# Layer 1 attention: one head's first key tile in two float32r parts, and the experts' rows added in one VectorE operation

### Which function is being tuned?

```python
x = x + tanh(g_ffn[0]) * L0_ffn(layernorm(x))        # the experts' rows, each with its weight
def L1_xattn(query, kv_source, w_q, w_k, w_v, w_o):
    q = (query @ w_q.T).reshape(B, T_q, 16, 16)
    k = (kv_source @ w_k.T).reshape(B, T_kv, 16, 16)
    v = (kv_source @ w_v.T).reshape(B, T_kv, 16, 16)
    attn = softmax(einsum('bqhd,bkhd->bhqk', q, k) * 16 ** -0.5, axis=-1)
    return einsum('bhqk,bkhd->bqhd', attn, v).reshape(B, T_q, 256) @ w_o.T
x = x + tanh(g_xattn[1]) * L1_xattn(layernorm(x), ctx_1024, ...)
```

### Which lines change?

The first head (`odd` 0) of a step takes its first key tile in a high part (`first_high`, a ScalarE copy) and a low part (`first_low`, a GpSimd subtraction) in two float32r products; the second head stays float32, and now comes first. `hi_act` and `lo_pool` count four tiles a step instead of three. The experts' rows are multiplied and added by one VectorE operation per tile; GpSimd's two operations and the semaphore `weighed` are gone. The additions for batch b + 2 move to steps 3 and 4 of a batch; those of batches 0 and 1 stand in VectorE's order before the loop.

```diff
+        pT0 = [sb("pT0_hi", [P, S], F32R), sb("pT0_lo", [P, S], F32R)]
...
-            def add_experts(b, t):
-                if t == 0:
-                    pool.wait_ge(x_load, max(16 * b + 16, 48))
-                    pool.wait_ge(fetch_done, 16 * TB * (b + 1))
-                k = TB * b + t
-                g.tensor_tensor(y[:, t], y[:, t], route_w[:, k:k + 1].to_broadcast([P, D]), ALU.mult).then_inc(weighed, 1)
-                pool.wait_ge(weighed, k + 1)
-                g.tensor_tensor(x[:, b % 4, t], x[:, b % 4, t], y[:, t], ALU.add).then_inc(x2_done, 1)
...
             def prob_low(n, kt):
-                pool.wait_ge(hi_act, 3 * n + kt)
+                pool.wait_ge(hi_act, KT1 * n + kt + 1)
...
+            def first_low(n):
+                pool.wait_ge(hi_act, KT1 * n + 1)
+                g.tensor_tensor(pT0[1][:], prob[:, 0, 0], pT0[0][:].bitcast(F32), ALU.subtract).then_inc(lo_pool, 1)
...
+                first_low(n)
                 prob_low(n, 1)
                 if soon and s < 2:
                     fetch(b + 2, 2 * s)
@@
                     fetch(b + 2, 2 * s + 1)
                 prob_low(n, 3)
-                if soon and s in (2, 3, 4):
-                    for t in ((0, 1), (2,), (3,))[s - 2]:
-                        add_experts(b + 2, t)
@@ scalar
             def exp(n, kt):
                 act.wait_ge(s_full, KT1 * n + kt + 1)
                 if n and kt:
-                    act.wait_ge(lo_pool, 3 * n - 3 + kt)
+                    act.wait_ge(lo_pool, KT1 * n - KT1 + kt + 1)
...
+            def first_high(n):
+                if n:
+                    act.wait_ge(first_done, n)
+                act.wait_ge(exp_done, KT1 * n + 1)
+                a(pT0[0][:], prob[:, 0, 0], ACT.Copy).then_inc(hi_act, 1)
...
+                first_high(n)
                 exp(n, 1)
@@ vector
+            def add_experts(b, t):
+                if t == 0:
+                    dve.wait_ge(x_load, max(16 * b + 16, 48))
+                    dve.wait_ge(fetch_done, 16 * TB * (b + 1))
+                k = TB * b + t
+                ve.scalar_tensor_tensor(x[:, b % 4, t], y[:, t], route_w[:, k:k + 1], x[:, b % 4, t], ALU.mult, ALU.add).then_inc(x2_done, 1)
...
             turn_low("ctx", 1, 0)
+            for t in range(TB):
+                add_experts(0, t)
             measure(0)
...
             for qt in range(TB):
                 maximum(2, qt)
+            for t in range(TB):
+                add_experts(1, t)
             measure(1)
...
                     maximum(n + AHEAD, 2)
+                if s in (3, 4) and soon:
+                    add_experts(b + 2, 2 * s - 6)
+                    add_experts(b + 2, 2 * s - 5)
@@ tensor, first_values
                 pe.wait_ge(exp_done, KT1 * n + 1)
-                for odd in range(2):
-                    last = t_.matmul(ps_v[0:VW, n % 2], window(n, 0, odd).bitcast(F32), prob[:, 0, odd], start=odd == 0, stop=False)
+                t_.matmul(ps_v[0:VW, n % 2], window(n, 0, 1).bitcast(F32), prob[:, 0, 1], start=True, stop=False)
+                pe.wait_ge(lo_pool, KT1 * n + 1)
+                for part in range(2):
+                    last = t_.matmul(ps_v[0:VW, n % 2], window(n, 0, 0), pT0[part][:], start=False, stop=False)
                 last.then_inc(first_done, 1)
...
             def values(n, kt):
-                pe.wait_ge(lo_pool, 3 * n + kt)
+                pe.wait_ge(lo_pool, KT1 * n + kt + 1)
```

More of the change, by code:

```diff
@@ L1287, in layer1_attention @@
         hi_act, lo_pool, first_done = sem("hi_act"), sem("lo_pool"), sem("first_done")
-        weighed, negated = sem("weighed"), sem("negated")
+        negated = sem("negated")
         values_done, o_copied, fin_step = sem("values_done"), sem("o_copied"), sem("fin_step")
@@ L1467, in _ @@
             pool.wait_ge(rstd_ready, 1)
-            for t in range(TB):
-                add_experts(0, t)
             inverse_std(0)
@@ L1472, in _ @@
                 fetch(1, t)
-            for t in range(TB):
-                add_experts(1, t)
             inverse_std(1)
```

### Where does the old version spend its time?

The page is one execution under the profiler, slowest core; times in us unless marked ns, Lnnn a source line. Parts: engine busy times, 40 slices in busy tenths (PEclk is TensorE's granted clock), DMA queues, the critical chain, the costliest instruction groups (busy, mean ns, idle before and its releaser), DMA issues. The chain is left out here.

```text
span 3558.4 us, 48917 instructions
## 1 busy us (share of the span) xinstructions
PE 3069.9 (86%) x18332; PEld 2490.9 (70%) x18332; DVE 2186.4 (61%) x3570; ACT 1806.1 (51%) x2811; POOL 1367.3 (38%) x1016
## 2 busy tenths in 40 slices
PE   4999999999999999999548838999999754999995
PEld 3878788787878878787438834545554454999985
DVE  4766766666676666665526637777777361566655
ACT  3555555555555555554124416888888611455541
POOL 2111111010111111110143326777777527299985
PEclk9999999999999999999569968999999956999997
DMA  7100000010100000000245452333333023177753
GB/s 228 37 9 30 13 27 13 10 30 7 33 10 30 10 27 13 8 18 1 74 146 186 157 160 77 108 110 114 107 96 93 29 90 143 59 232 229 234 172 118
DMA packets 216247, 292.61 MB, mean 82 GB/s; under 512 B 19555, under 2 KB 158978, under 8 KB 216032
## 3 DMA queue, kind: packets, MB, share of 16 engines
q1 hardware_dynamic: 205536, 260.79, 23.5%
q0 software_dynamic: 10496, 28.92, 2.4%
HBM read 208.06 MB, written 81.53 MB: 81 GB/s over the span
## 5 line engine op out<-in xcount | busy, mean ns | idle before, releaser
L295 POOL TENSOR_TENSOR a_w_stage<-a_w_stage,a_consts 128x256 f32<-128x256 f32 x64 | 39.8, 622 | 1352.0 <-PE a_scores L36 1159.9
L1462 POOL TENSOR_TENSOR c_pT_lo<-c_prob,c_pT_hi 128x1024 fp32r<-128x1024 f32 x192 | 455.5, 2380 | 145.9 <-ACT c_pT_hi L1544 141.4
L377 ACT ACTIVATE a_prob<-a_scores,a_neg_max 128x1024 f32<-128x1024 f32 x256 | 285.1, 1114 | 440.3 <-DVE a_neg_max L485 439.9
L485 DVE TENSOR_REDUCE a_neg_max<-a_scores 128x1 f32<-128x1024 f32 x256 | 310.6, 1213 | 217.6 <-PE a_scores L36 215.8
L1652 DVE TENSOR_REDUCE c_neg_max<-c_max 128x2 f32<-128x1024 f32 x248 | 302.4, 1219 | 82.5 <-PE c_max L1858 82.4
L432 DVE TENSOR_TENSOR a_pT_lo<-a_probT,a_pT_hi 128x512 fp32r<-128x512 f32 x512 | 328.4, 682 | 34.8 <-ACT a_pT_hi L370 31.7
L1538 ACT ACTIVATE c_prob<-c_scores 128x1024 f32<-128x1024 f32 x256 | 260.9, 1019 | 103.2 <-PE c_scores L1869 98.6
L370 ACT ACTIVATE a_pT_hi<-a_probT 128x512 fp32r<-128x512 f32 x512 | 279.4, 599 | 63.0 <-PE a_probT L682 61.0
L682 PE MATMUL a_probT<-k_ident,a_prob 128*128 128x128 f32 x2048 | 270.4, 274 | 14.9 <-DVE a_pT_lo L432 14.9
L34 PE MATMUL m_h<-m_rT_hi,m_w_hi 128*128 128x256 f32 x880 | 259.3, 295 | 15.0 <-POOL m_w_lo L2233 8.0
L35 PE MATMUL m_h<-m_rT_lo,m_w_hi 128*128 128x256 f32 x880 | 253.7, 288 | 16.6 <-issue 16.3
(11 more groups left out here) (332 smaller groups left out, 8848.7 us busy)
## 6 DMA issues: line engine op xcount, KB each, us to landing
m_w_in<-L_ffn_w_in SPq DMA_DIRECT2D x117, 512.0 KB
e_w_in<-L_ffn_w_in SPq DMA_DIRECT2D x32, 1024.0 KB, 7.3
qk_dram<-c_stage SPq DMA_DIRECT2D x64, 256.0 KB
c_q_rows<-qk_dram SPq DMA_DIRECT2D x32, 512.0 KB, 5.0
c_k_rows<-qk_dram SPq DMA_DIRECT2D x32, 512.0 KB, 5.7
rows_in_dram<-a_zero SPq DMA_DIRECT2D x1, 10240.0 KB, 37.6
m_row_in<-rows_in_dram SPq DMA_DIRECT2D x39, 256.0 KB
rows_out_dram<-m_res SPq DMA_DIRECT2D x39, 256.0 KB, 4.1
```

The source lines that it names most:

```text
L377: a(prob[:, qt, :], ps_s[:, qt % 2, :], ACT.Exp, bias=neg_max[:, qt:qt + 1], accum_out=row_sum[:, par, qt:qt + 1]).then_inc(exp_done, 1)
L485: ve.tensor_reduce(neg_max[:, qt:qt + 1], ps_s[:, qt % 2, :], AX.X, ALU.max, negate=True).then_inc(max_done, 1)
L1462: g.tensor_tensor(flat(pT[1][:, kt - 1]), flat(prob[:, kt]), flat(pT[0][:, kt - 1]).bitcast(F32), ALU.subtract).then_inc(lo_pool, 1)
```

### How long did it take before?

| | |
|---|---|
| median of 3 runs | 3562.1 us (3555.72 to 3563.22) |
| profiled execution, its own time | 3560.13 us |
| its span | 3558.4 us |
| busy: PE, DVE, ACT, POOL | 3069.9, 2186.4, 1806.1, 1367.3 us |
| mean granted TensorE clock | 0.931 of full speed |
| loop of 64 steps | about 2157 to 2821 us |

### Faster or slower?

Run time went up by 0.74%.

The changed kernel takes 3587.2 us (median of 10 runs, 3580.07 to 3599.09) beside 3562.5 us for the kernel before (10 runs, 3554.32 to 3569.22); the ratio is 1.0074, 95% interval 1.006 to 1.0089. It is slower, where 17 us faster were forecast. The profiled executions have spans of 3588.6 and 3558.4 us, 30.2 us apart.

What follows compares the result with a forecast made beforehand. The prediction took TensorE's order of work to set the loop's pace. It summed 30 us saved - 4 (ScalarE) - 7 (GpSimd) - 2 (before the loop) = 17 us saved, 3545 us, range 3530 to 3561.

Steps and rivals of the forecast that it cites:

- the experts' rows take about 0.45 us a tile on VectorE: VectorE, after the gathers: about 0.45 us a tile, fitting between maxima, except before the loop.
- the split's load on GpSimd: GpSimd, each loop step: an added 128x512 subtraction, half of 2.38 us, taken as 1.2 us.
- The saving on TensorE: TensorE, each loop step: one head's float32 product, 0.93 us, becomes two passes, 0.46 us; saves 0.47 us, 30 us in all.
- over-full: GpSimd, two steps with gathers per batch: needs 10.6 of 9.4 us; six batches lose about 1.2 us each, 7 us.
- ScalarE's backlog: ScalarE, each loop step: an added 128x512 copy, about 0.6 us, mostly hidden in idle time; 4 us of loss taken.
- Ahead of the loop: VectorE before the loop: four tiles of experts' rows add about 2 us.
- The other side: Loop: TensorE's first product waits for ScalarE and GpSimd in turn; about 8 us growth, to 3570 us; slower 0.09.

### Why was the prediction wrong?

The changed kernel took 3587.2 us beside 3562.5; 3545 were forecast. A step's length below is the time from its first exponential to the next step's, in the loop of 64 steps, eight (0 to 7) for each batch.

**What decided: VectorE's addition waits for GpSimd.** The prediction said that the experts' rows take about 0.45 us a tile on VectorE and fit between its maxima. Alone that size is right: ahead of the loop, with GpSimd idle, an addition takes 0.46 to 0.48 us. That they fit in without a wait is the step that failed, a cost put at nothing. In the loop the 24 additions took 2.02 us in the mean and up to 7.68 us, since GpSimd's subtractions (2.38 us each) were running, and VectorE's next maximum, TensorE's next product of that kind and all behind it in TensorE's order came late. With a maximum over one SBUF tensor in the same place (0.40 us each), and so without the experts' rows of batches 2 to 7, the loop took 654.3 us instead of 688.9. So the additions cost 34.6 us of the loop: 14.0 us in step 4 of six batches (11.93 instead of 9.60 us), 13.8 us more in three of these steps that took 15.7 to 18.1 us, 5.1 us in step 5 (11.82 instead of 10.97), and 1.7 us in steps 6 and 7 together. By the medians of all runs it is 27 us of the whole kernel (3587.2 and 3560.1 us). With the additions moved alone, and the first key tile left in float32, the loop was 15.9 us longer than before and the whole kernel took 3579.2 us beside 3561.5. This is the main cause of the slowdown.

The profile of the kernel with both changes shows it in one row, the loop's additions on VectorE (busy us, mean ns):

```profile
L1681 DVE SCALAR_TENSOR_TENSOR c_x<-c_y,route_w,c_x 128x256 f32<-128x256 f32 x24 | 47.5, 2017 | 0.0
```

The Trainium skill states the rule, on the page "SBUF — State Buffer", section "Who interferes with whom": "A DVE instruction with two SBUF inputs contends with a GpSimd instruction that reads SBUF". It also says there that a `tensor_reduce` never does, and here 24 of them took 396 to 410 ns under the same load; the trace agrees with both. The same page says, under "SBUF: two separate sides", that the pair of ports which VectorE and GpSimd share is held for one whole instruction; the trace agrees for 20 of the 24 additions, which ended 0.28 or 0.29 us after the subtraction that was running when they came, even where the next one stood right behind it. Two waited through one subtraction more (3.14 us) and one through three more (7.68 us); for these the measured price is more than one instruction, and why they did not get in earlier is not shown.

**The two halves of the change made each other worse.** The prediction counted the split's load on GpSimd and the additions' move off it apart. The split's subtraction (1.29 us a step, by its median) put GpSimd behind. With it reduced to one column, the longest addition fell from 7.68 to 2.60 us and the loop from 688.9 to 673.3 us; with the additions moved and no split, none took over 2.60 us either. Taking 5.4 us of experts' work a batch off GpSimd paid nothing in the kernel where only that was done.

**The saving on TensorE: right in kind, and the right size a step.** 0.47 us was forecast for one head's float32 product of the first key tile, and 0.40 or 0.41 us measured by the medians of steps 0, 1 and 3 (the first batch's step 1 gained nothing) and in most steps of the last two batches (142.2 instead of 147.1 us for these). Here the step that failed was to multiply it by 64. With the additions' stalls out of the way (the kernel with the maximum over one tensor) six batches took 512.0 us instead of 514.0, where 48 times 0.41 would be 20 us. The rest went three ways:

- Step 2 of a batch, behind two steps with gathers: 10.64 us instead of 9.84, though TensorE had 0.41 us less to do. GpSimd was over-full by 1.2 us a batch, as forecast (7 us in six batches); with its subtraction on one column the step took 9.63 us. The size is in part luck: the forecast found each of two steps with gathers over-full by 1.2 us and counted it once, and the steps with gathers themselves lost nothing.
- Steps 5 and 6 together: 24.36 us, 24.33 before. Here the kernel before already waited for VectorE, which does the statistics between its maxima, so a shorter TensorE stretch bought nothing; TensorE's wait for a maximum in step 6 grew from 1.36 to 1.79 us. These 5 us were not in the sum. That VectorE holds this pair of steps is read from the waits; no run changed it.
- Step 7: 12.66 us instead of 11.35, by TensorE's clock (12.65 in the changed kernel). In both kernels TensorE waits 2.05 us there for a low part of `y`. Before, the clock stayed at 2.4 GHz behind that wait in four of six batches; in the changed kernel it fell to 1.2 GHz in all six, for about 3.4 us, which makes 1.5 us each (without the additions' stalls in four, and in step 6 in the other two). The rows are that wait in the third batch and a window from 1.5 us behind it, before and then in the changed kernel (busy time of PE, PEld, DVE, ACT, POOL, then the granted clock, 1.00 and 0.54):

```profile
2402.50 0.63 PE L1787 MATMUL c_side<-k_ident,c_y 128*128 128x128 f32 x4 [2.05 <-DVE c_yT_lo L1622]
...
2404.00:2407.00 3.00, 3.00 (x15) 1.71 (x14) 1.76 (x3) 2.91 (x4) 1.15 (x1) 1.00 0.07 24
```
```profile
2422.51 0.63 PE L1799 MATMUL c_side<-k_ident,c_y 128*128 128x128 f32 x4 [2.05 <-DVE c_yT_lo L1620]
...
2424.00:2427.00 3.00, 3.00 (x9) 1.82 (x9) 1.75 (x2) 2.17 (x3) 1.15 (x1) 0.54 0.08 26
```

In 3 us the engine is busy throughout in both, with 15 matmuls before and 9 after. Over the fourth batch TensorE was busy 80.20 of 85.22 us before, and 80.89 of 92.54 us in the changed kernel:

```profile
2411.01:2496.23 85.22, 80.20 (x402) 43.06 (x400) 61.65 (x86) 70.03 (x87) 67.60 (x40) 1.00 0.38 112
```
```profile
2432.30:2524.84 92.54, 80.89 (x401) 44.64 (x402) 69.87 (x90) 73.69 (x95) 72.59 (x39) 0.96 0.34 103
```

Why the same wait is followed by a fall in one kernel and not in the other is not settled by these runs. The Trainium skill (page "TensorE: Matmul & The Clock Gate", Part 1) says that the gate follows how busy the engine has been of late. That fits the fourth batch, in which TensorE was busy for 94% of the time before and for 87% in the changed kernel, but no run isolates it. TensorE's smaller work is not needed for it: with the additions moved and no split, the clock fell behind the same wait in five of six batches, and step 7 took 12.81 us.

**ScalarE's backlog: wrong.** 4 us were set aside for the copy of the first head's tile (0.64 us). With that copy on one column the loop was 654.0 instead of 654.3 us: it fits into the time in which ScalarE waits for scores.

**Ahead of the loop: not shown.** 2 us were forecast for four additions there. The first exponential came 2.2 us later in the changed kernel but only 0.25 us later with the additions moved alone, and kernels with the same work there began between 2154.9 and 2160.5 us.

**The other side was named by the wrong mechanism.** The prediction's way to a slower kernel was the chain through ScalarE and GpSimd in every step, at 3570 us. Its 8 us go with ScalarE's 0.6 us against the 0.47 us saved; with GpSimd's 1.2 us it would have been 47 us. Steps 0, 1 and 3 show neither. The split alone is slower than before, 3572.4 us beside 3561.5, but by another path: in step 6 a VectorE operation on 128x3 elements, 0.17 us alone, took 1.49 us instead of 0.77, until the GpSimd subtraction ended under which it had started, and TensorE waited 2.5 us for the maximum behind it and then ran at half clock (step 6 took 15.58 us, 12.97 before). The loop with the split alone was 5.6 us longer than before; the rest of its 10.9 us is not explained.

So each half alone is slower (3572.4 us for the split, 3579.2 us for the additions on VectorE). Of the 27.8 us by which the changed kernel's loop is longer, the additions are 34.6 us, against 6.8 us that all else in the change gives back.

### What carries over to other kernels?

Before work is moved from GpSimd to VectorE, look at what GpSimd does at that moment and how many SBUF tensors the moved operation reads: its duration alone (0.46 us here) is then no price. The price was mostly what was left of the GpSimd operation running at that moment (an addition took 2.6 us under one of 2.4 us), and in 3 of 24 cases more (3.1 to 7.7 us). No run here put the additions at a place where GpSimd idles. A first look is the spread between shortest, median and longest duration of VectorE's operations of one shape; the kernel before already had one of 0.17 us at a median of 0.77. And a saving on the pacing engine is to be taken step by step, only in the steps that have no wait in them: here it held in full in three of the eight steps of a batch.

### What did the runs show of the hardware that was not expected?

- An addition on VectorE that met a GpSimd subtraction ended 0.28 or 0.29 us after a subtraction's end, in 71 of the 72 additions of the three loops that have them, and in 68 of these after the first one that ended. It got in between two subtractions that stood back to back, and the second then took 2.56 us instead of 2.36. The three that were passed over by one or three subtractions are all in the changed kernel.
- A `tensor_scalar` of VectorE on 128x3 elements waits too (0.17 us alone, 0.41 to 1.52 us under GpSimd), though it reads one SBUF tensor: it ended 0.02 to 0.03 us after the running subtraction in all eight kernels.
- The stretches at the lower clock: 10 of them, 41 us in all, in the loop of the changed kernel from 2190 us on; two, 10.2 us, in that of the kernel before; six, 20.5 us, with the additions moved alone, where TensorE's work is the same as before.
